# Attention scores of a graph and transformer kernel as three fp32r products of high and low parts

## The chip, the cores and the metric

The kernel runs on one core of one Trainium2 chip. The metric is device time of one execution, in microseconds, as the median of several runs. The engines are named as in the profile: PE (TensorE matmul), PEld (its weight loads), DVE (VectorE), ACT (ScalarE), POOL (GpSimd) and SP (SyncE, which issues the weight transfers).

## What is computed

Two stages run one after the other on 256 tokens of 768 features: a graph attention network (two layers, 8 heads and 1 head), and a transformer of 4 layers. The change is in the attention of the transformer, which has 12 heads of 64 features:

```python
for i in range(L):                                   # L = 4
    nx = t5_layer_norm(h, ln1[i])
    q = (nx @ attn_q[i]).reshape(b, s, H, DK)        # H = 12, DK = 64
    k = (nx @ attn_k[i]).reshape(b, s, H, DK)
    v = (nx @ attn_v[i]).reshape(b, s, H, DK)
    scores = jnp.einsum('bqhd,bkhd->bhqk', q, k) + bias
    attn = jax.nn.softmax(scores, axis=-1)
    ctx = jnp.einsum('bhqk,bkhd->bqhd', attn, v).reshape(b, s, H * DK)
    ...
```

Behind this come the output projection, a second norm and a feed-forward part (with 8 experts in every second layer). All is fp32.

## The kernel before

**Products.** Nearly all matrix products are made of three fp32r products: each operand is kept as a high part (the value rounded to fp32r) and a low part (the rest), and the product is high x high + high x low + low x high, summed in PSUM (`split3`, `by_features`, `by_tokens`). Only the products inside attention, scores and context, and the transposes are plain fp32.

**Weights.** They come as slabs of 128 x 2304, one transfer each, into a ring of 4 slots (`RING`). For each slab ACT writes the high part (`split_pos` in the ACT program, line 414, a copy of the whole slab) and DVE the low part (line 737, or in halves by `split_half`, line 749). ACT's copy into a slot waits until PE has used up the slab that was in the slot before: it waits for `slab_used` to reach the slab's number less 3. PE raises `slab_used` once for each slab, at the last product that reads it. In a layer, with p0 as its first slab, p0 holds the queries of heads 0 to 5, p0+1 the keys, p0+2 the values; p0+3, p0+4 and p0+5 hold the same for heads 6 to 11; p0+6 and p0+7 are the output projection. So the copy of p0+7 waits for PE's last use of p0+3.

**Features.** PE makes queries and keys in 12 pieces `feature(n)` of 128 features by 256 tokens: n = 0 to 2 are queries from p0, 3 to 5 keys from p0+1, 6 to 8 queries from p0+3, 9 to 11 keys from p0+4. Each is 18 fp32r matmuls of 256 columns into one PSUM bank. DVE's `evict(n)` (line 1157) multiplies the piece by a row of norms and writes it to `qT` or `kT`; `qk_ready` counts these.

**Attention of a pair of heads.** `scores(ly, j)` on PE makes the scores of heads 2j and 2j+1, which lie on partitions 0 to 63 and 64 to 127 of piece j of queries and of keys: for each of two blocks of 128 queries and each head, one fp32 product. DVE takes bias and maximum (`scores_max`, line 1069), ACT the exponentials (`scores_exp`, line 608), DVE divides by the sum (`scores_norm`), PE transposes (`turn_probs`, line 1548), ACT copies to `probT` (`probT_copy`, line 617), PE multiplies by the values (`context(ly, first, n)` for n pairs, line 1562), ACT and DVE split the context into `hid_hi` and `hid_lo` (`context_high`, line 621, and `context_low`, line 1087).

**Order.** The order of every engine is written out by hand, layer by layer, and each engine works strictly in it. In PE's order the attention steps stand between features and values, which have no need of them.

Of the kernel before, what the change touches and what calls it, by code (L numbers as in the profile page):

```python
# [60 lines left out]
FEATURE_BANK = (0, 1, 2, 7, 0, 1, 1, 7, 0, 1, 7, 0)  # L61
# [28 lines left out]
def build(nc, x, src, dst, slabs, avec, a2, b1c, b2, ln1c, ln2c, lnf, rel, ident_in,  # L90
          iota_in, buckets_in, earlier_in, out):
    with ExitStack() as ctx:
        def sb(name, shape, dt=F32):
            return ctx.enter_context(nc.sbuf_tensor(name, shape, dt))

        def sem(name):
            return ctx.enter_context(nc.semaphore(name))
# [62 lines left out]
        lnf_sb = sb("lnf_sb", [P, D])  # L160
        qT = sb("qT", [P, KC, N])
        kT = sb("kT", [P, KC, N])
        v_nat = sb("v_nat", [P, NB, D])
# [22 lines left out]
        cw = sb("cw", [P, NB, NE])  # L186
# [64 lines left out]
        qk_ready = sem("qk_ready")  # L251
        v_part = sem("v_part")
# [45 lines left out]
        def halves(b):  # L298
            return bank[b][:, :].rearrange("p (c n) -> p c n", c=2)
# [102 lines left out]
        def _(act):  # L402
# [14 lines left out]
            def split_pos(it, pos):  # L417
                split(*divmod(pair_slab(it, pos), RING), *slab_shape(pos))
# [205 lines left out]
            for it in range(L // 2):  # L624
                for par in range(2):
# [14 lines left out]

                    split_pos(it, p0 + 2)
                    split_pos(it, p0 + 3)
                    split_pos(it, p0 + 4)
                    scores_exp(ly, 0)
# [3 lines left out]
                    value_copy(1)  # L648
                    probT_copy(ly, 0)
                    split_pos(it, p0 + 6)  # L650
                    probT_copy(ly, 1)
                    scores_exp(ly, 2)
                    context_high(ly, 0, 2)
                    split_pos(it, p0 + 7)
                    probT_copy(ly, 2)
                    context_high(ly, 2, 1)
                    scores_exp(ly, 3)
                    scores_exp(ly, 4)
                    split_pos(it, p0 + 8)
                    value_copy(2)  # L660
# [66 lines left out]
        def _(dve):  # L727
# [410 lines left out]
            for it in range(L // 2):  # L1138
                for par in range(2):
# [9 lines left out]
                    def evict(n):  # L1149

                        slab, c = divmod(n, 3)
                        if c < 2:
                            dve.wait_ge(qk_part, ly * 8 + (2 * slab + c + 1))
                        else:
                            dve.wait_ge(slab_used, pair_slab(it, p0 + slab + slab // 2 + 1))
                        t = kT if slab % 2 else qT
                        nc.vector.tensor_tensor(t[:, 3 * (slab // 2) + c, :], bank[FEATURE_BANK[n]][:, 0:N],
                                                rms_row[:, :], ALU.mult).then_inc(qk_ready, 1)

                    for n in range(3):  # L1160
                        evict(n)
                    split_pos(it, p0 + 2)
                    evict(3)
                    split_half(it, p0 + 3, 0)
                    evict(4)
                    split_half(it, p0 + 3, 1)
                    evict(5)
                    scores_max(ly, 0)
                    scores_max(ly, 1)
                    split_half(it, p0 + 4, 0)  # L1170
                    scores_norm(ly, 0)
# [3 lines left out]
                    split_half(it, p0 + 5, 0)  # L1175
                    evict(7)
                    split_half(it, p0 + 5, 1)
                    scores_max(ly, 2)
                    context_low(ly, 0, 2)
                    scores_norm(ly, 2)  # L1180
                    evict(8)
                    evict(9)
                    split_half(it, p0 + 6, 0)
                    split_half(it, p0 + 6, 1)
                    evict(10)
                    context_low(ly, 2, 1)
                    scores_max(ly, 3)
                    scores_max(ly, 4)
                    evict(11)
                    scores_norm(ly, 3)  # L1190
                    split_half(it, p0 + 7, 0)
# [88 lines left out]
        def _(pe):  # L1280
# [244 lines left out]
            def scores(ly, j):  # L1525

                if j == 4:
                    pe.wait_ge(pT_ready, ly * H + 6)
                elif j >= 2:
                    pe.wait_ge(max_ready, ly * H + (2, 6, None, 8)[j - 2])  # L1530
                pe.wait_ge(qk_ready, ly * 12 + (j + 4 if j < 3 else j + 7))
                for qb in range(NB):
                    for b in range(2):
                        rows = slice(b * DK, (b + 1) * DK)
                        last = nc.tensor.matmul(halves(SCORE_BANK[j] + b)[:, qb, :],
                                                qT[rows, j, qb * P:(qb + 1) * P], kT[rows, j, :],
                                                start=True, stop=True)
                        if qb == NB - 1:
                            last.then_inc(s_full, 1)
# [36 lines left out]
            for it in range(L // 2):  # L1576
                for par in range(2):
# [302 lines left out]
```

## Time and profile before

| | us |
|---|---|
| median of 3 runs | 679.97 |
| lowest and highest run | 679.54, 680.38 |
| profiled execution | 680.25 |
| its span, first to last instruction | 678.6 |
| PE busy (4322 matmuls) | 659.7 |
| DVE busy | 496.0 |
| ACT busy | 387.4 |

The four transformer layers begin at about 299, 380, 486 and 566 us. Times in the rows below are microseconds from the span's start, of layer 0 unless said. A matmul's duration includes its way through the array, so matmuls overlap; what counts is the time from one start to the next.

### The profile page before, as it was taken

The page shows a single profiled execution, that of the slowest core. Times are in us where ns is not written, and L with a number is a line of the kernel's source. Part 1 is how long each engine was busy: PE and PEld are TensorE (multiplying, and loading weights), DVE is VectorE, ACT ScalarE, POOL GpSimd, SP SyncE. Part 2 cuts the span into 40 slices and gives each one's busy share as a digit, 9 for nine tenths or more (in the row PEclk, how much of TensorE's full clock was granted, in tenths as well). Part 3 has the DMA queues.
Part 4 walks back from the last instruction along what each step waited for, and adds up shares of the span by engine and source line. Part 5 has one row for each costly group of instructions (what it writes and reads, how often), then busy time and mean ns, then how long its engine had stood idle before and what let it go on. Part 6 is the DMA issues. An engine that isn't in the chain of part 4 may idle for free.

```text
span 678.6 us, 11417 instructions
## 1 busy us (share of the span) xinstructions
PE 659.7 (97%) x4322; PEld 613.3 (90%) x4322; DVE 496.0 (73%) x1181; ACT 387.4 (57%) x700; POOL 16.4 (2%) x31
## 2 busy tenths in 40 slices
PE   8999999999999999999999999999999999999994
PEld 6899999999999998889888998889998889988894
DVE  6997869596777877778675787648686757876493
ACT  3334645637474747246674866557576747665561
POOL 1000000000000000020000000000000000000000
PEclk9999999999999999999999999999999999999998
DMA  8835344463726333345441243304554422343001
GB/s 338 283 118 187 140 187 162 163 239 120 261 105 251 137 120 139 141 161 211 132 188 72 71 159 141 140 18 141 209 211 145 175 71 80 150 141 141 17 1 46
DMA packets 15121, 100.29 MB, mean 148 GB/s; under 512 B 2485, under 2 KB 2658, under 8 KB 5986
## 3 DMA queue, kind: packets, MB, share of 16 engines
q1 hardware_dynamic: 12032, 89.18, 36.2%
q0 software_dynamic: 1936, 9.86, 3.7%
q10 hardware_dynamic: 1106, 0.61, 0.4%
q8 instruction: 31, 0.51, 0.3%
q14 instruction: 16, 0.13, 0.1%
HBM read 98.83 MB, written 0.81 MB: 147 GB/s over the span
## 4 chain that ended last, share of the span: by engine, by line
issue 58%; PE 28%; DVE 9%; ACT 4%; POOL 1%; ACTq 0%; POOLq 0%; DVEq 0%
PE bank L1283 6%; PE bank L1285 6%; PE bank L1284 6%; PE bank L1407 4%; DVE w_lo L737 3%; PE bank L1452 1%; PE bank L1441 1%; ACT w_hi L414 1%; ACT elu L465 1%; PE bank L1307 1%; PE bank L1304 1%; PE bank L1302 1%; ACT elu L470 1%; POOL rs_out L364 1%; DVE prod L796 1%
## 5 line engine op out<-in xcount | busy, mean ns | idle before, releaser
L414 ACT ACTIVATE w_hi<-raw 128x2304 fp32r<-128x2304 f32 (+3 forms) x77 | 154.9, 2032 | 11.2 <-PE bank L1307 7.3
L737 DVE TENSOR_TENSOR w_lo<-raw,w_hi 128x2304 fp32r<-128x2304 f32 (+3 forms) x57 | 136.7, 2400 | 13.8 <-ACT w_hi L414 11.6
L1283 PE MATMUL bank<-w_hi,act_hi 128*128 128x384 f32 x306 | 105.4, 345 | 3.8 <-DVE w_lo L737 1.5
L1285 PE MATMUL bank<-w_hi,act_lo 128*128 128x384 f32 x306 | 102.4, 335 | 0.0
L1284 PE MATMUL bank<-w_lo,act_hi 128*128 128x384 f32 x306 | 102.3, 334 | 0.0
L1283 PE MATMUL bank<-act_hi,w_hi 128*128 128x256 f32 x336 | 97.7, 291 | 0.0
L1284 PE MATMUL bank<-act_lo,w_hi 128*128 128x256 f32 x336 | 94.9, 282 | 0.0
L1285 PE MATMUL bank<-act_hi,w_lo 128*128 128x256 f32 x336 | 94.9, 282 | 0.0
L1283 PEld LDWEIGHTS bank<-act_hi,w_hi 128*128 128x128 f32 x336 | 64.1, 191 | 2.9 <-issue 2.9
L608 ACT ACTIVATE prob<-prob,nmax 128x256 f32<-128x256 f32 x96 | 47.6, 498 | 30.8 <-DVE nmax L1069 30.8
L1284 PEld LDWEIGHTS bank<-act_lo,w_hi 128*128 128x128 f32 x336 | 64.2, 191 | 0.0
L1285 PEld LDWEIGHTS bank<-act_hi,w_lo 128*128 128x128 f32 x336 | 64.2, 191 | 0.0
L1283 PEld LDWEIGHTS bank<-w_hi,act_hi 128*128 128x128 f32 x306 | 57.5, 188 | 6.7 <-DVE w_lo L737 1.9
L1284 PEld LDWEIGHTS bank<-w_lo,act_hi 128*128 128x128 f32 x306 | 57.5, 188 | 0.2
L1285 PEld LDWEIGHTS bank<-w_hi,act_lo 128*128 128x128 f32 x306 | 57.4, 188 | 0.0
L1302 PE MATMUL bank<-w_hi,hid_hi 128*128 128x384 f32 x162 | 55.9, 345 | 0.0
L1304 PE MATMUL bank<-w_lo,hid_hi 128*128 128x384 f32 x162 | 54.3, 335 | 0.0
L749 DVE TENSOR_TENSOR w_lo<-raw,w_hi 128x1152 fp32r<-128x1152 f32 x40 | 53.7, 1350 | 0.0
L1283 PE MATMUL bank<-w_hi,hid_hi 128*128 128x384 f32 x150 | 50.8, 339 | 0.0
L1285 PE MATMUL bank<-w_hi,hid_lo 128*128 128x384 f32 x150 | 50.2, 335 | 0.0
L1284 PE MATMUL bank<-w_lo,hid_hi 128*128 128x384 f32 x150 | 50.1, 334 | 0.0
L1069 DVE CUSTOM_DVE_ANT_0 prob<-bank,bias 128x256 f32<-128x256 f32 x96 | 34.5, 420 | 15.3 <-issue 15.3
(200 smaller groups left out, 1201.9 us busy)
## 6 DMA issues: line engine op xcount, KB each, us to landing
raw<-in_slabs SPq DMA_DIRECT2D x71, 1152.0 KB, 5.2
av<-in_avec POOLq DMA_DIRECT2D x8, 768.0 KB, 4.4
bias<-dist_dram POOLq DMA_DIRECT2D x1, 2304.0 KB, 9.8
raw<-in_slabs SPq DMA_DIRECT2D x2, 672.0 KB, 3.9
raw<-in_slabs SPq DMA_DIRECT2D x2, 576.0 KB, 7.0
res<-in_x SPq DMA_DIRECT2D x2, 384.0 KB, 3.6
av<-in_a POOLq DMA_DIRECT2D x1, 768.0 KB, 4.6
out<-v_nat SPq DMA_DIRECT2D x2, 384.0 KB, 2.3
```

The costliest lines, as they stand in the source:

```text
L364: nc.gpsimd.tensor_tensor(rs_out[:, :], rs_in[:, :], minus_half[:, :], ALU.pow)\
L414: nc.scalar.activation(w_hi[0:rows, r, 0:n], raw[0:rows, r, 0:n], ACT.Copy)\
L608: nc.scalar.activation(prob[:, b, qb, :], prob[:, b, qb, :], ACT.Exp, scale=-1.0, bias=nmax[:, b, qb:qb + 1], accum_out=psums[:, b, qb:qb ...
L737: nc.vector.tensor_tensor(w_lo[0:rows, r, 0:n], raw[0:rows, r, 0:n], w_hi[0:rows, r, 0:n].bitcast(F32), ALU.subtract)\
L749: ins = nc.vector.tensor_tensor(w_lo[:, r, at], raw[:, r, at], w_hi[:, r, at].bitcast(F32), ALU.subtract)
L1069: ins = nc.vector.tensor_tensor_reduce(out=prob[:, b, qb, :], in0=halves(SCORE_BANK[j] + hd % 2)[:, qb, :], in1=bias[:, hd, back], scale=- ...
L1283: nc.tensor.matmul(to, a_hi, b_hi, start=start, stop=False)
L1284: nc.tensor.matmul(to, a_hi, b_lo, start=False, stop=False)
L1285: return nc.tensor.matmul(to, a_lo, b_hi, start=False, stop=stop)
L1302: nc.tensor.matmul(to, a_hi[:, c, tok], part(w_hi, r, c, 0, HALF), start=start and c == 0, stop=False)
L1304: nc.tensor.matmul(to, a_hi[:, c, tok], part(w_lo, r, c, 0, HALF), start=False, stop=False)
L1407: last = nc.tensor.matmul(halves(banks[p])[:, c, :], h_nat[:, buf, s, (2 * p + c) * P:(2 * p + c + 1) * P], gpT[:, buf, s, :], start=s == ...
```

## The change

Queries and keys are no longer kept as fp32 in `qT` and `kT`, but as a high and a low part each. DVE's `evict(n)` writes the piece, times the row of norms, to one of two tiles `qk`; ACT's new `feature_high(n)` copies it to the high part (`q_hi` or `k_hi`), and DVE's new `feature_low(n)` subtracts that from it into the low part. `q_hi` and `q_lo` are the tiles `hid_hi` and `hid_lo`, whose piece j is free until the context of pair j is written. `evict` waits until the low part of the piece two places earlier is done, since it uses the same tile `qk`. PE's `scores` waits for low parts (`qk_lo_ready`) and makes three fp32r products for each block of queries and head, the two heads taking turns at each.

Feature 8 moves behind features 9 and 10 in PE's order, and so in the order of the evictions (`FEATURE_ORDER`); two halves of slab splits move on DVE. `qT` and `kT` stay for the feed-forward part; a small tile `cw` shares its place with `rank`.

```diff
-FEATURE_BANK = (0, 1, 2, 7, 0, 1, 1, 7, 0, 1, 7, 0)
+FEATURE_BANK = (0, 1, 2, 7, 0, 1, 1, 7, 7, 0, 1, 0)
+FEATURE_ORDER = (0, 1, 2, 3, 4, 5, 6, 7, 9, 10, 8, 11)
...
+        q_hi, q_lo = hid_hi, hid_lo
+        qk = sb("qk", [P, 2, N])
...
+                    def feature_high(n):
+                        slab, c = divmod(n, 3)
+                        place = FEATURE_ORDER.index(n)
+                        act.wait_ge(qk_ready, ly * 12 + place + 1)
+                        t = k_hi if slab % 2 else q_hi
+                        nc.scalar.activation(t[:, 3 * (slab // 2) + c, :], qk[:, place % 2, :], ACT.Copy)\
+                            .then_inc(qk_hi_ready, 1)
...
                     split_pos(it, p0 + 2)
+                    for n in range(3):
+                        feature_high(n)
                     split_pos(it, p0 + 3)
+                    feature_high(3)
+                    feature_high(4)
                     split_pos(it, p0 + 4)
+                    feature_high(5)
...
                     value_copy(1)
+                    feature_high(6)
                     probT_copy(ly, 0)
                     split_pos(it, p0 + 6)
+                    feature_high(7)
                     probT_copy(ly, 1)
...
-                        t = kT if slab % 2 else qT
-                        nc.vector.tensor_tensor(t[:, 3 * (slab // 2) + c, :], bank[FEATURE_BANK[n]][:, 0:N],
+                        place = FEATURE_ORDER.index(n)
+                        if ly or place >= 2:
+                            dve.wait_ge(qk_lo_ready, ly * 12 + place - 1)
+                        nc.vector.tensor_tensor(qk[:, place % 2, :], bank[FEATURE_BANK[n]][:, 0:N],
                                                 rms_row[:, :], ALU.mult).then_inc(qk_ready, 1)
...
+                    def feature_low(n):
...
+                        dve.wait_ge(qk_hi_ready, ly * 12 + place + 1)
+                        hi, lo = (k_hi, k_lo) if slab % 2 else (q_hi, q_lo)
+                        at = 3 * (slab // 2) + c
+                        nc.vector.tensor_tensor(lo[:, at, :], qk[:, place % 2, :], hi[:, at, :].bitcast(F32),
+                                                ALU.subtract).then_inc(qk_lo_ready, 1)
...
-                    for n in range(3):
-                        evict(n)
+                    evict(0)
+                    evict(1)
+                    feature_low(0)
+                    evict(2)
+                    feature_low(1)
                     split_pos(it, p0 + 2)
...
-                pe.wait_ge(qk_ready, ly * 12 + (j + 4 if j < 3 else j + 7))
+                pe.wait_ge(qk_lo_ready, ly * 12 + (4, 5, 6, 9, 10, 12)[j])
                 for qb in range(NB):
-                    for b in range(2):
-                        rows = slice(b * DK, (b + 1) * DK)
-                        last = nc.tensor.matmul(halves(SCORE_BANK[j] + b)[:, qb, :],
-                                                qT[rows, j, qb * P:(qb + 1) * P], kT[rows, j, :],
-                                                start=True, stop=True)
-                        if qb == NB - 1:
-                            last.then_inc(s_full, 1)
+                    for n, (q, k) in enumerate(((q_hi, k_hi), (q_hi, k_lo), (q_lo, k_hi))):
+                        for b in range(2):
+                            rows = slice(b * DK, (b + 1) * DK)
+                            last = nc.tensor.matmul(halves(SCORE_BANK[j] + b)[:, qb, :],
+                                                    q[rows, j, qb * P:(qb + 1) * P], k[rows, j, :],
+                                                    start=n == 0, stop=n == 2)
+                            if qb == NB - 1 and n == 2:
+                                last.then_inc(s_full, 1)
...
                     context(ly, 0, 2)
                     pe.wait_ge(v_ready, ly * 4 + 2)
-                    feature(8)
+                    feature(9)
                     evicted(7)
-                    feature(9)
+                    feature(10)
                     turn_probs(ly, 2)
                     evicted(8)
-                    feature(10)
+                    feature(8)
                     context(ly, 2, 1)
                     scores(ly, 3)
```

How the rows of ACT stand in the middle of a layer, from the context of pairs 0 and 1 (`hid_hi<-bank` of 512 columns) to that of pair 2 (256 columns). `w_hi<-raw` is the split of slab p0+7. Before:

```order
L621 ACTIVATE hid_hi<-bank 128x512
L414 ACTIVATE w_hi<-raw 128x2304
L617 ACTIVATE probT<-bank 128x512 x2
L621 ACTIVATE hid_hi<-bank 128x256
L608 ACTIVATE prob,psums<-prob,nmax 128x256 x8
```

After:

```order
L629 ACTIVATE hid_hi<-bank 128x512
L422 ACTIVATE w_hi<-raw 128x2304
L655 ACTIVATE k_hi<-qk 128x256 x2
L625 ACTIVATE probT<-bank 128x512 x2
L655 ACTIVATE hid_hi<-qk 128x256
L629 ACTIVATE hid_hi<-bank 128x256
L616 ACTIVATE prob,psums<-prob,nmax 128x256 x8
```

The high parts of features 9 and 10 stand between the split of p0+7 and the copies of `probT` for pair 2, that of feature 8 (`hid_hi<-qk`) behind these copies; the split itself keeps its place.

The rows of DVE at the same place, from the division of the last head of pair 2 (`prob<-prob,prec`) to the context of pair 2. `w_lo<-raw,w_hi` of 1152 columns is half the split of p0+6. Before:

```order
L1081 TENSOR_SCALAR prob<-prob,prec 128x256 x2
L1157 TENSOR_TENSOR qT<-bank,rms_row 128x256
L1157 TENSOR_TENSOR kT<-bank,rms_row 128x256
L749 TENSOR_TENSOR w_lo<-raw,w_hi 128x1152 x2
L1157 TENSOR_TENSOR kT<-bank,rms_row 128x256
L1087 TENSOR_TENSOR hid_lo<-bank,hid_hi 128x256
```

After:

```order
L1109 TENSOR_SCALAR prob<-prob,prec 128x256 x2
L1187 TENSOR_TENSOR qk<-bank,rms_row 128x256
L777 TENSOR_TENSOR w_lo<-raw,w_hi 128x1152
L1197 TENSOR_TENSOR k_lo<-qk,k_hi 128x256
L1187 TENSOR_TENSOR qk<-bank,rms_row 128x256
L777 TENSOR_TENSOR w_lo<-raw,w_hi 128x1152
L1197 TENSOR_TENSOR k_lo<-qk,k_hi 128x256
L1187 TENSOR_TENSOR qk<-bank,rms_row 128x256
L1115 TENSOR_TENSOR hid_lo<-bank,hid_hi 128x256
```

The three evictions here, of features 8, 9 and 10 before, are now of 9, 10 and 8, and the low part of feature 9 stands ahead of the eviction of feature 10.

## Rows read from the trace of the kernel before

**Rows 1.** The page, part 1: busy us (share of the span) and instructions

```profile
PE 659.7 (97%) x4322; PEld 613.3 (90%) x4322; DVE 496.0 (73%) x1181; ACT 387.4 (57%) x700; POOL 16.4 (2%) x31
```

**Rows 2.** Timeline of PE, 311.5 to 314.1: start, duration, line, operation, count

```profile
311.53 0.28 PE L1284 MATMUL bank<-act_lo,w_hi 128*128 128x256 f32 x1
311.65 0.28 PE L1285 MATMUL bank<-act_hi,w_lo 128*128 128x256 f32 x1
311.86 2.00 PE L1535 MATMUL bank<-kT,qT 64*128 64x256 f32 x16
313.78 0.44 PE L1283 MATMUL bank<-w_hi,act_hi 128*128 128x384 f32 x1
```

**Rows 3.** Timeline of ACT, three stretches between 303 and 334: idle time and releaser behind

```profile
303.62 6.15 ACT L414 ACTIVATE w_hi<-raw 128x2304 fp32r<-128x2304 f32 x3
313.84 0.51 ACT L608 ACTIVATE prob<-prob,nmax 128x256 f32<-128x256 f32 x1 [4.06 <-DVE nmax L1069]
...
322.92 1.09 ACT L617 ACTIVATE probT<-bank 128x512 f32<-128x512 f32 x2 [0.67 <-PE bank L1548]
323.89 2.13 ACT L414 ACTIVATE w_hi<-raw 128x2304 fp32r<-128x2304 f32 x1
325.94 1.09 ACT L617 ACTIVATE probT<-bank 128x512 f32<-128x512 f32 x2
...
331.78 2.13 ACT L414 ACTIVATE w_hi<-raw 128x2304 fp32r<-128x2304 f32 x1 [0.97 <-PE bank L1285]
```

**Rows 4.** Timeline of DVE, 305 to 323

```profile
305.02 1.08 DVE L1157 TENSOR_TENSOR qT<-bank,rms_row 128x256 f32<-128x256 f32 x3
306.02 2.55 DVE L737 TENSOR_TENSOR w_lo<-raw,w_hi 128x2304 fp32r<-128x2304 f32 x1
...
322.48 0.42 DVE L1157 TENSOR_TENSOR qT<-bank,rms_row 128x256 f32<-128x256 f32 x1 [0.60 <-PE bank L1285]
```

**Rows 5.** The line of the scores: duration ns min/median/max, first and last start

```profile
L1535 PEld LDWEIGHTS bank<-kT,qT x192: 182/187/187, 311.9 to 617.8; 64*128 64x128 f32 x192
L1535 PE MATMUL bank<-kT,qT x192: 376/376/480, 311.9 to 618.0; 64*128 64x256 f32 x192
```

**Rows 6.** Timeline of the weight loads, 312.17 to 312.20

```profile
312.18 0.19 PEld L1535 LDWEIGHTS bank<-kT,qT 64*128 64x128 f32 x2
```

**Rows 7.** The tile hid_hi: two instructions of the experts with the new shapes

```profile
L706 ACT ACTIVATE hid_hi<-qT x12: 417/418/420, 467.5 to 658.3; 128x256 fp32r<-128x256 f32 x12
L1245 DVE TENSOR_TENSOR hid_lo<-qT,hid_hi x12: 414/419/425, 468.1 to 658.8; 128x256 fp32r<-128x256 f32 x12
```

**Rows 8.** Timeline of PE, three stretches between 327 and 337

```profile
327.34 2.00 PE L1562 MATMUL bank<-probT,v_nat 128*64 128x256 f32 x16
329.26 0.38 PE L1283 MATMUL bank<-act_hi,w_hi 128*128 128x256 f32 x1
...
331.40 0.28 PE L1285 MATMUL bank<-act_hi,w_lo 128*128 128x256 f32 x1
...
336.58 0.28 PE L1285 MATMUL bank<-act_hi,w_lo 128*128 128x256 f32 x1
336.79 0.44 PE L1562 MATMUL bank<-probT,v_nat 128*64 128x256 f32 x2
```

**Rows 9.** The line of ACT's splits: what ended its idle time, us and times

```profile
  PE bank L1285: 3.9, 4
```

**Rows 10.** Timeline of PE, 271.5, between the two stages

```profile
271.53 0.44 PE L1283 MATMUL bank<-w_hi,act_hi 128*128 128x384 f32 x1 [1.54 <-DVE w_lo L737]
```

**Rows 11.** Stretches: length, PE busy (count), granted clock, DMA share, GB/s

```profile
268.00:273.00 5.00, 3.46 (x20) 1.00 0.10 15
669.50:672.50 3.00, 0.00 (x0) 1.00 0.00 0
673.00:676.00 3.00, 0.00 (x0) 0.50 0.33 131
```

More of the change, by code:

```diff
@@ L160, in build @@
         lnf_sb = sb("lnf_sb", [P, D])
+        with ExitStack() as kctx:
+            k_hi = kctx.enter_context(nc.sbuf_tensor("k_hi", [P, KC, N], F32R))
+            k_lo = kctx.enter_context(nc.sbuf_tensor("k_lo", [P, KC, N], F32R))
+        q_hi, q_lo = hid_hi, hid_lo
         qT = sb("qT", [P, KC, N])
         kT = sb("kT", [P, KC, N])
+        qk = sb("qk", [P, 2, N])
         v_nat = sb("v_nat", [P, NB, D])
@@ L185, in build @@
         gden = sb("gden", [P, NB])
-        cw = sb("cw", [P, NB, NE])
+        cw = rank
         bank = [ctx.enter_context(nc.psum_tensor(f"bank{b}", [P, 512], F32)) for b in range(8)]
@@ L251, in build @@
         qk_ready = sem("qk_ready")
+        qk_hi_ready = sem("qk_hi_ready")
+        qk_lo_ready = sem("qk_lo_ready")
         v_part = sem("v_part")
@@ L654, in _ @@
                     split_pos(it, p0 + 7)
+                    feature_high(9)
+                    feature_high(10)
                     probT_copy(ly, 2)
+                    feature_high(8)
                     context_high(ly, 2, 1)
@@ L659, in _ @@
                     split_pos(it, p0 + 8)
+                    feature_high(11)
                     value_copy(2)
@@ L1155, in evict @@
                             dve.wait_ge(slab_used, pair_slab(it, p0 + slab + slab // 2 + 1))
-                        t = kT if slab % 2 else qT
-                        nc.vector.tensor_tensor(t[:, 3 * (slab // 2) + c, :], bank[FEATURE_BANK[n]][:, 0:N],
+                        place = FEATURE_ORDER.index(n)
+                        if ly or place >= 2:
+                            dve.wait_ge(qk_lo_ready, ly * 12 + place - 1)
+                        nc.vector.tensor_tensor(qk[:, place % 2, :], bank[FEATURE_BANK[n]][:, 0:N],
                                                 rms_row[:, :], ALU.mult).then_inc(qk_ready, 1)
-                    for n in range(3):
-                        evict(n)
+                    def feature_low(n):
+                        slab, c = divmod(n, 3)
+                        place = FEATURE_ORDER.index(n)
+                        dve.wait_ge(qk_hi_ready, ly * 12 + place + 1)
[8 more added lines that the diff above has]
+                    feature_low(1)
                     split_pos(it, p0 + 2)
                     evict(3)
+                    feature_low(2)
+                    evict(4)
+                    feature_low(3)
+                    feature_low(4)
                     split_half(it, p0 + 3, 0)
-                    evict(4)
-                    split_half(it, p0 + 3, 1)
                     evict(5)
                     scores_max(ly, 0)
+                    feature_low(5)
                     scores_max(ly, 1)
+                    split_half(it, p0 + 3, 1)
+                    scores_norm(ly, 0)
                     split_half(it, p0 + 4, 0)
-                    scores_norm(ly, 0)
                     scores_norm(ly, 1)
@@ L1175, in _ @@
                     split_half(it, p0 + 5, 0)
+                    feature_low(6)
                     evict(7)
                     split_half(it, p0 + 5, 1)
+                    feature_low(7)
                     scores_max(ly, 2)
@@ L1180, in _ @@
                     scores_norm(ly, 2)
-                    evict(8)
                     evict(9)
                     split_half(it, p0 + 6, 0)
+                    feature_low(9)
+                    evict(10)
                     split_half(it, p0 + 6, 1)
-                    evict(10)
+                    feature_low(10)
+                    evict(8)
                     context_low(ly, 2, 1)
                     scores_max(ly, 3)
+                    feature_low(8)
                     scores_max(ly, 4)
@@ L1190, in _ @@
                     scores_norm(ly, 3)
+                    feature_low(11)
                     split_half(it, p0 + 7, 0)
```

## Prediction

> **What bounds the kernel now.** The first view is the share of busy time: PE is busy for 97% of the span, DVE for 73%, ACT for 57% [rows 1]. A share alone would not show that PE is the bound inside attention, so the second view is PE's order in time. Features follow each other with starts 0.12 us apart, and the two score calls stand between them with no pause but that of the switch: the last feature matmul starts at 311.65, the scores at 311.86, the next product at 313.78 [rows 2]. PE never waits for data there; ACT and DVE wait for PE [rows 3, 4]. So whatever shortens PE's own list is gained in full, and whatever makes PE wait is paid in full.
>
> **What the scores cost, and what the new form costs.** A call scores(j) holds 4 fp32 products, each recorded as two matmuls: 192 records for 96 products [rows 5]. Two calls are 16 records in the 1.92 us from 311.86 to 313.78 [rows 2]. One record lasts 376 ns [rows 5], and two weight loads of 0.19 us start within the same 0.03 us [rows 6], so the two heads, on different halves of the rows, run side by side. Taking off about 0.2 us for entering and leaving, a pair of records takes 1.72 / 8 = 0.215 us, and a call 4 x 0.215 = 0.86 us.
>
> The new call has 12 fp32r products, 6 pairs. The trace has no fp32r product on 64 rows. The nearest row is the full-height fp32r product with the same 256 columns, starts 0.12 us apart [rows 2]. If the heads run side by side as now, a call is 6 x 0.12 = 0.72 us, a gain of 0.14; if not, 12 x 0.12 = 1.44 us, a loss of 0.58. The best case is half the fp32 pair's 0.215, since a fp32 product is recorded as two: 6 x 0.107 = 0.64, a gain of 0.22. I take 0.14, because the fp32 records show the heads side by side and the change keeps them on the same rows and in separate banks. With 6 calls in each of 4 layers that is **24 x 0.14 = 3.4 us gained** (0.85 in a layer).
>
> **What the split adds off PE.** Every layer gets 12 copies on ACT and 12 subtractions on DVE. The same shapes take 418 ns and 419 ns [rows 7]; in a row three DVE instructions of that size take 1.08 us [rows 4], so each costs about 0.33 us: 4 us more for each engine and layer. Both engines have that much idle time: ACT waits 4.06 us in one place alone [rows 3]. As load it costs nothing. The cost is in order: both engines work strictly in the written order, and the chain evict (DVE), high (ACT), low (DVE) now stands behind slab splits of 2.1 us. With a ring of two tiles qk, the third evict also waits for the first low. I followed this chain through a layer and looked for the places where PE would arrive first.
>
> *Start.* ACT runs the split of p0+2 from 303.62, three splits in 6.15 us, each about 2.01 us from the next [rows 3]. high(0) is free at 305.64, low(0) at 306.1, evict(2) moves from 305.7 to about 306.6, and the split of p0+2 on DVE from 306.02 [rows 4] to 307.2. Then evict(3) 309.7, low(2) 310.0, evict(4) 310.5, low(3) 310.8 to 311.2. PE wants scores(0) at 311.86 [rows 2], so 0.5 us is left: no cost. Scores(1) needs low(4), done at 311.8, 0.9 us ahead.
>
> *context(0, 2).* DVE reaches evict(6) about 0.5 us later than at 322.48 [rows 4], since six lows (2 us) eat its idle time. ACT's copy of probT for pair 0 now stands behind high(6) and slips from 322.92 to about 323.8; behind it come the split of p0+6, high(7) and the copies of pair 1, from 325.94 [rows 3] to about 327.15, 1.2 us later. PE, 0.4 us early by then, has the first pair's context (about 0.96 of the 1.92 us from 327.34 to 329.26 [rows 8]) as cover. The old slack, from the end of the copies at 327.03 to 327.34, was 0.3. So it waits 1.2 + 0.4 - 0.3 - 0.96, about **0.4 us a layer** (0 to 0.6).
>
> *context(2, 1): the place that decides.* ACT's split of p0+7 needs the ring slot of slab p0+3, which feature(8) is the last to read. In the trace ACT idles 0.97 us for exactly that: the last matmul of feature(8) starts at 331.40, the split at 331.78 [rows 3, 8]. Then PE still has features 9 and 10 and the turn of pair 2, some 5 us, as cover. The change makes feature(8) the last of the three and leaves the split of p0+7 where it was, ahead of high(9), high(10) and the copies of probT. So nothing of these starts before PE has finished feature(8), and PE's next step, context(2, 1), needs the copies. Counted from the start of feature(8)'s last matmul: 0.38 to the split [rows 3, 8]; 2.02 for the split; high(9) 0.42 and 0.05 to DVE; low(9) 0.34; evict(10), which stands behind low(9) on DVE, 0.42; 0.05 to ACT and high(10) 0.32; two copies 1.09 [rows 3]; 0.14 to PE. The sum is 5.23 us. Now it is 336.79 - 336.58 = 0.21 [rows 8]. **PE waits 5.0 us more in each layer.** The lower end is 4.5, if PE gets through one head while the other head's copy runs. Nothing wins it back later: DVE sits at low(9) and ACT at the split while PE works, and their lists move behind PE's.
>
> All four layers show this place alike (the waits of ACT for feature(8) sum to 3.9 us in 4 times [rows 9]).
>
> **The sum** for a layer is -0.85 + 0.4 + 5.0 = +4.55 us, for four +18.2. The profiled execution took 680.25 us, 678.6 of it span; 698.45 follows, or 698.2 on the scale of the median 679.97.
>
> **The clock.** The longest idle time of PE inside the program is 1.54 us [rows 10], and the granted clock over 268 to 273 stays 1.00 (2.4 GHz). At the end PE issues nothing from 669.5 on; the clock is 1.00 up to 672.5 and 0.50 (1.2 GHz) from 673 [rows 11]. The new pause lies between these two cases. A fall makes what comes next, context(2, 1) and two score calls (1.0 and 1.9 us now), take up to twice as long: 0 to 2.9 us. I take 2 us and one fall in the four pauses: **+2.0, 700.2 us**. With no fall it is 698.2, with four 706.2. The Trainium skill, TensorE: Matmul & The Clock Gate, section "HAM oscillation", says against this change that gaps between bursts of matmuls send the array back to its low clock, once for each gap. By that rule alone it would be 706; the trace agrees for the long gap at the end and shows a short one that did no harm.
>
> **Rivals.**
> 1. *The heads take turns.* If fp32r products of two row halves don't overlap, a call costs 1.44 us, 0.72 more than I take, 17.3 us in all: 717.5 us. For it: each product has a load of 128 columns of its own, and the full-height row of 0.12 can't tell whether load or product sets it. Against it: the loads of the two heads stand side by side now [rows 6]. The Trainium skill, same page, section "LDWEIGHTS (loading the stationary operand)", gives a load its time by its columns, whatever the rows; from its formula, 128 columns at 1.2 GHz, twelve loads in series would take an estimated 1.28 us, and the kernel about 714. Its Part 3 lets loads overlap where the row groups differ, and there the trace agrees. Chance 8%.
> 2. *The clock falls in every pause*, because all are alike: 706 us, up to 710. Chance 18%.
> 3. *Faster: PE doesn't wait.* If the slot of p0+7 were free before feature(8), ACT would split at 331 and the chain would end before PE comes. The 3.4 us stay: 676.6 us. It decides at a chain shorter than PE's cover. Against it: the split started 0.38 us after feature(8)'s last matmul [rows 3, 8]. Chance 4%. In between, with only small waits eating the gain (0.4 to 0.9 us a layer), about 680: chance 3%.
>
> **How the numbers follow.** The forecast (pause, heads side by side, up to two falls) has 67%: 700.2 us. The bounds: a pause of 4.5, no wait at context(0, 2) and pairs at 0.107 give 4 x (4.5 - 1.3) = 12.8, or 692.8 us; four falls with the upper waits give 707 to 710. A range from 693.5 to 708 leaves out rivals 1 and 3, the case in between and the top of rival 2. A measurement of this kernel can tell about 0.2% from no change; so faster 4%, within 3%, slower 93%.
>
> **What would show it.** Right: in each layer a pause of PE of 4 to 5 us ahead of the matmuls of probT and v_nat, ended by ACT's copy of probT; ACT's split just ahead of it, released by PE; DVE idle until ACT's high part; score calls of 12 matmuls in about 0.9 us with entry and exit. Wrong in the term of the products: such calls at 1.6 us. Wrong in the clock: a granted clock of 1.00 throughout, or one that falls four times. Wrong altogether: no pause there, or ACT's split of p0+7 starting before feature(8) ends.

## The result and the profile after

| | before | changed |
|---|---|---|
| median, us (4 runs each) | 679.75 | 706.3 |
| lowest and highest, us | 679.13, 680.38 | 705.99, 707.43 |
| span of the profiled execution, us | 678.6 | 704.3 |

The ratio is 1.0393, with a 95% interval of 1.0375 to 1.0411: the change makes the kernel 26.55 us slower. 700.2 was forecast, in a range of 693.5 to 708.

The page of the changed kernel, part 1 and two groups of part 5 (columns as in [rows 1]; in part 5: busy us, mean ns, idle us ahead of the group and what ended most of it). L422 is ACT's split of slabs, L1616 PE's context:

```profile
PE 667.3 (95%) x4418; PEld 620.4 (88%) x4418; DVE 511.0 (73%) x1229; ACT 403.8 (57%) x748; POOL 16.4 (2%) x31
...
L422 ACT ACTIVATE w_hi<-raw 128x2304 fp32r<-128x2304 f32 (+3 forms) x77 | 155.6, 2031 | 31.3 <-PE bank L1338 23.9
...
L1616 PE MATMUL bank<-probT,v_nat 128*64 128x256 f32 x192 | 32.1, 431 | 18.1 <-ACT probT L625 17.6
```

Against [rows 1], PE's share falls from 97% to 95% although it has 96 more matmuls. DVE and ACT are busy 15.0 and 16.4 us longer: 48 instructions each at about 0.33 us. The two groups hold the message: PE idles 17.6 us ahead of its context for ACT's copy of `probT`, and ACT idles 23.9 us for a product of PE, where before it was 3.9 [rows 9].

**The place.** PE's timeline in the middle of layer 0, as [rows 8] show it before (some rows left out):

```profile
336.51 0.28 PE L1338 MATMUL bank<-act_hi,w_lo 128*128 128x256 f32 x1
341.19 2.36 PE L1616 MATMUL bank<-probT,v_nat 128*64 128x256 f32 x8 [4.40 <-ACT probT L625]
343.48 0.58 PE L1589 MATMUL bank<-k_hi,hid_hi 64*128 64x256 f32 x2
343.86 0.41 PE L1589 MATMUL bank<-k_lo,hid_hi 64*128 64x256 f32 x2
344.07 0.41 PE L1589 MATMUL bank<-k_hi,hid_lo 64*128 64x256 f32 x2
...
344.68 0.28 PE L1589 MATMUL bank<-k_hi,hid_lo 64*128 64x256 f32 x2
344.79 0.29 PE L1589 MATMUL bank<-k_hi,hid_hi 64*128 64x256 f32 x2
```

From the start of the last feature matmul (now of feature(8)) to that of context(2, 1) it is 4.68 us; before it was 0.21 [rows 8]. All four layers have the same 4.68.

ACT and then DVE at the same place:

```profile
336.89 2.12 ACT L422 ACTIVATE w_hi<-raw 128x2304 fp32r<-128x2304 f32 x1 [5.97 <-PE bank L1338]
338.92 0.40 ACT L655 ACTIVATE k_hi<-qk 128x256 fp32r<-128x256 f32 x1
340.14 0.42 ACT L655 ACTIVATE k_hi<-qk 128x256 fp32r<-128x256 f32 x1 [0.82 <-DVE qk L1187]
340.46 1.06 ACT L625 ACTIVATE probT<-bank 128x512 f32<-128x512 f32 x2
```

```profile
339.35 0.43 DVE L1197 TENSOR_TENSOR k_lo<-qk,k_hi 128x256 fp32r<-128x256 f32 x1 [4.59 <-ACT k_hi L655]
```

This is the chain of the prediction, link by link: ACT idles 5.97 us in its split of p0+7 until feature(8) is through, 0.38 behind the last matmul's start; then comes the split, high(9), low(9) on DVE (which had idled 4.59 us for it), the eviction of feature 10, high(10), and at last the copies. While PE finishes its features, both helpers stand still, ACT from 330.91 on and DVE from 334.76; while they work, PE stands still.

**The clock.** Stretches of the changed kernel (length, busy us and count of PE, PEld, DVE, ACT, POOL, granted clock, DMA share, GB/s), the pause and what follows in layer 0, the end of the pause in layer 1, then the stretches at the low clock in layers 1, 2 and 3:

```profile
336.75:341.15 4.40, 0.04 (x1) 0.00 (x0) 1.80 (x3) 3.44 (x5) 0.00 (x0) 1.00 0.00 0
341.20:344.60 3.40, 3.40 (x18) 2.11 (x20) 1.27 (x4) 1.13 (x3) 0.00 (x0) 0.50 0.64 206
...
423.30:426.50 3.20, 0.03 (x1) 0.00 (x0) 0.61 (x2) 2.43 (x2) 0.00 (x0) 1.00 0.00 0
426.55:433.30 6.75, 5.57 (x34) 4.09 (x35) 4.04 (x16) 2.97 (x8) 0.00 (x0) 0.50 0.48 175
...
539.20:546.00 6.80, 5.81 (x35) 4.33 (x36) 4.09 (x17) 3.15 (x10) 0.00 (x0) 0.50 0.50 175
628.00:631.30 3.30, 3.30 (x20) 2.29 (x20) 1.02 (x3) 0.88 (x3) 0.00 (x0) 0.50 0.71 226
```

The granted clock falls to 0.50 (1.2 GHz) in all four layers, but not at the same point. In layers 0 and 3 it is 1.00 through the pause and falls as PE starts again (341.19 and 627.74). In layers 1 and 2 it is down by 426.55 and 539.20, while PE starts again only at 427.73 and 540.19. While it is low, PE's rows read double: context(2, 1) from 341.19 to 343.48 takes 2.29 us where it took about 1.0, and pairs of score products start 0.21 us apart at 343.86, but 0.11 at 344.68, with the clock back at 1.00.

**The calls and the first context.** PE's timeline at the two score calls ([rows 2] before), and at context(0, 2) ([rows 8] before):

```profile
311.37 0.28 PE L1338 MATMUL bank<-act_hi,w_lo 128*128 128x256 f32 x1
311.58 0.39 PE L1589 MATMUL bank<-k_hi,hid_hi 64*128 64x256 f32 x2
311.81 0.28 PE L1589 MATMUL bank<-k_lo,hid_hi 64*128 64x256 f32 x2
...
313.19 0.45 PE L1336 MATMUL bank<-w_hi,act_hi 128*128 128x384 f32 x1
...
326.58 2.69 PE L1616 MATMUL bank<-probT,v_nat 128*64 128x256 f32 x16
329.20 0.39 PE L1336 MATMUL bank<-act_hi,w_hi 128*128 128x256 f32 x1
```

Two calls take 1.61 us where they took 1.92: 0.155 us less for each, with the heads side by side. context(0, 2) takes 2.62 us instead of 1.92: a wait of 0.70 inside it. ACT's rows tell for what:

```profile
324.74 2.13 ACT L422 ACTIVATE w_hi<-raw 128x2304 fp32r<-128x2304 f32 x1
326.76 0.41 ACT L655 ACTIVATE hid_hi<-qk 128x256 fp32r<-128x256 f32 x1
327.06 1.08 ACT L625 ACTIVATE probT<-bank 128x512 f32<-128x512 f32 x2
```

The copies of pair 1 start at 327.06, behind the split of p0+6 and high(7), and PE is there at 326.58 already.

### The profile page after: what moved, and what is told of

The parts are those of the page before. It is cut to its first block, busy times and chain, and to the rows that moved or that the text cites. A ratio compares the mean times of both kernels' runs of the same rounds, so it can differ in the third digit from the quotient of the medians.

```text
span 704.3 us, 11748 instructions
## 1 busy us (share of the span) xinstructions
PE 667.3 (95%) x4418; PEld 620.4 (88%) x4418; DVE 511.0 (73%) x1229; ACT 403.8 (57%) x748; POOL 16.4 (2%) x31
## 4 chain that ended last, share of the span: by engine, by line
issue 59%; PE 25%; DVE 9%; ACT 4%; POOL 1%; DMA 1%; ACTq 0%; POOLq 0%; DVEq 0%
PE bank L1336 6%; PE bank L1338 6%; PE bank L1337 6%; PE bank L1460 3%; DVE w_lo L765 2%; PE bank L1505 1%; ACT w_hi L422 1%; ACT elu L473 1%; DMA idx_i<-in_dst 1%; PE bank L1360 1%; PE bank L1357 1%; PE bank L1355 1%; ACT elu L478 1%; POOL rs_out L372 1%; DVE prod L824 1%
## 5 line engine op out<-in xcount | busy, mean ns | idle before, releaser
L422 ACT ACTIVATE w_hi<-raw 128x2304 fp32r<-128x2304 f32 (+3 forms) x77 | 155.6, 2031 | 31.3 <-PE bank L1338 23.9
L1616 PE MATMUL bank<-probT,v_nat 128*64 128x256 f32 x192 | 32.1, 431 | 18.1 <-ACT probT L625 17.6
```

The source lines that it names most:

```text
L422: nc.scalar.activation(w_hi[0:rows, r, 0:n], raw[0:rows, r, 0:n], ACT.Copy)\
L1616: last = nc.tensor.matmul(halves(CTX_BANK)[b * DK:(b + 1) * DK, j - first, :], v_nat[:, kb, hd * DK:(hd + 1) * DK], probT[:, hd % PB, kb, ...
```

## The experiments

The runs below are compared by their medians and by the length of the four layers, from the transposes of `spread` (L1625, L1571 before) that open a layer to those of the next, and to the last matmul in layer 3. Each ratio is to the kernel before on the same chip, whose medians were 679.7 to 680.1.

| kernel | layer 0 | layer 1 | layer 2 | layer 3 | sum less before | median us |
|---|---|---|---|---|---|---|
| before | 80.53 | 105.53 | 80.53 | 99.61 | 0 | 679.75 |
| changed | 86.52 | 112.49 | 87.53 | 105.68 | +26.0 | 706.3 |
| split late | 80.67 | 105.40 | 80.66 | 99.48 | 0.0 | 680.01 |
| old order of features | 80.70 | 105.73 | 80.71 | 99.79 | +0.7 | 680.71 |
| PE kept busy | 85.12 | 110.11 | 85.08 | 104.19 | +18.3 | 698.5 |
| head by head | 87.73 | 111.70 | 87.08 | 106.89 | +27.2 | 705.91 |
| split in the middle | 83.53 | 110.13 | 86.25 | 102.65 | +16.4 | 696.93 |
| copies first | 79.55 | 104.59 | 79.57 | 98.63 | -3.9 | 675.95 |
| the same, fp32 call | 80.53 | 105.53 | 80.53 | 99.63 | 0.0 | 679.5 |
| the same, equal rows | 83.56 | 108.58 | 83.59 | 102.67 | +12.2 | 692.26 |
| the same, short pause | 81.06 | 106.07 | 81.08 | 100.12 | +2.1 | 682.09 |

The theory after the result: the place of one instruction, ACT's split of p0+7, makes the pauses, and the clock that falls behind them makes the rest. Its rivals: the new order of features does harm by itself, or the added work does.

**1. The split behind what the pause waits for.**

```diff
-                    split_pos(it, p0 + 7)
                     feature_high(9)
                     feature_high(10)
                     probT_copy(ly, 2)
                     feature_high(8)
                     context_high(ly, 2, 1)
+                    split_pos(it, p0 + 7)
```

> One edit of the changed kernel: on ACT the split of slab p0+7 moves from ahead of the high parts of features 9 and 10 to behind the context of pair 2. Theory (order): PE's pause of 4.68 us ahead of context(2, 1) comes from that place alone, so it goes in all four layers, the granted clock stays 1.00, and 679 us follow: 680 of before, less 24 calls x 0.15 us, plus 0.7 us a layer for the wait that is left in context(0, 2). Rival (load): the 24 added instructions a layer on ACT and DVE make PE late wherever they stand; then a pause of 2 us or more stays at context(2, 1) or right behind it, and 690 us or more are measured.

Measured: 680.01 us, ratio to the kernel before 1.0004 (0.9994 to 1.0014). PE's timeline at the place, some rows left out:

```profile
335.49 0.28 PE L1338 MATMUL bank<-act_hi,w_lo 128*128 128x256 f32 x1
335.70 1.26 PE L1616 MATMUL bank<-probT,v_nat 128*64 128x256 f32 x8
336.89 0.39 PE L1589 MATMUL bank<-k_hi,hid_hi 64*128 64x256 f32 x2
```

The pause is gone (0.21 us from start to start), and with it every fall of the clock: 26.3 us come back by moving one line. All that stays of the change is as long as the kernel before, which leaves a question: where do the calls' gains go? By the rows of this run context(0, 2) still takes 2.63 us, 0.71 over 1.92, and context(2, 1) takes 1.19 (335.70 to 336.89), 0.17 over the 1.02 that it takes without a wait (338.56 to 339.58 in experiment 6). So a layer has -0.98 + 0.71 + 0.17 = -0.10 us (0.98 is six calls at the 0.163 of experiment 6), and layers 1 and 3 measure -0.13. Layers 0 and 2 are 0.27 longer than that; by the rows all of that has come by the end of the turn of pair 5: counted from the layer's first transposes, PE enters it 0.13 to 0.15 later than in layers 1 and 3 and takes 0.12 longer over it.

**2. The old order of the features, the split where the change has it.** Features 8, 9, 10 on PE, in the evictions, high and low parts:

```diff
-                    feature(9)
+                    feature(8)
                     evicted(7)
-                    feature(10)
+                    feature(9)
                     turn_probs(ly, 2)
                     evicted(8)
-                    feature(8)
+                    feature(10)
                     context(ly, 2, 1)
```

> The changed kernel with features 8, 9 and 10 in the order of the kernel before, on PE, in the evictions and in the parts (scores of pairs 3 and 4 wait for one piece more); ACT's split of p0+7 stays where it is. Theory (order): with feature 8 first, the split has its slot 5 us earlier, so the pause goes here too: 677 to 680 us, clock 1.00. Rival (load): 690 us or more. If only one of this run and of the run with the late split loses its pause, the place of the split and the place of feature 8 are not one and the same cause.

Measured: 680.71 us, ratio 1.0015 (1.0006 to 1.0025). Here too there is no pause and no fall. The price of this order is a wait of PE inside the score calls, for the low part of feature 10:

```profile
337.81 0.28 PE L1589 MATMUL bank<-k_hi,hid_lo 64*128 64x256 f32 x2
338.25 0.38 PE L1589 MATMUL bank<-k_hi,hid_hi 64*128 64x256 f32 x2 [0.16 <-DVE k_lo L1197]
```

Neither the order of features nor the place of the split makes the pause alone; only both together put feature(8), the split and the copies into one row. The rival that the added work is the cost of the 26 us falls with both runs, as both carry all of it.

**3. PE kept busy in the pause.** This takes the clock's fall away and leaves the pause: products of the identity with itself, whose result nobody reads, stand ahead of context(2, 1).

```diff
                     feature(8)
+                    pe.wait_ge(ctx_lo_ready, ly * (H // 2) + 2)
+                    keep_busy(18)
                     context(ly, 2, 1)
```

> The changed kernel, with 18 matmuls of the identity put on PE ahead of context(2, 1), into a bank that is free there: PE still can't go on before ACT's copies, but it isn't idle. Theory: the four falls of the granted clock come from PE's idleness, and cost 26.0 - 4 x (4.47 + 0.70 - 0.93) = 9 us; they go, the pause stays: 697 us, clock 1.00. Rival: the clock falls for another reason, or a fall costs little; then 705 to 707 us, with falls as before.

Measured: 698.5 us, ratio to before 1.0276 (1.0259 to 1.0293). PE's timeline (a part), then the granted clock behind the place:

```profile
336.63 0.28 PE L1338 MATMUL bank<-act_hi,w_lo 128*128 128x256 f32 x1
336.75 4.18 PE L1343 MATMUL bank<-ident 128*128 128x128 f32 x36
341.32 1.47 PE L1616 MATMUL bank<-probT,v_nat 128*64 128x256 f32 x8 [0.38 <-ACT probT L625]
342.72 0.38 PE L1589 MATMUL bank<-k_hi,hid_hi 64*128 64x256 f32 x2
```

```profile
341.20:344.60 3.40, 3.28 (x34) 2.56 (x35) 2.27 (x11) 1.32 (x4) 0.00 (x0) 1.00 0.57 176
```

The wait from feature(8) to the context is as long as before, 4.69 us, but nothing falls: 706.3 - 698.5 = 7.8 us is the clock's share of the loss. By layers it is 1.40, 2.38, 2.45 and 1.49 us, more where the low clock lasted longer. The run also shows the second half of the pause's price, which the low clock hid: context(2, 1) takes 1.40 us (341.32 to 342.72), 0.38 over its usual 1.02, since the copy of the pair's second head is still running.

**4. The products head by head.** The two heads no longer alternate: three products of one head, then three of the other.

```diff
-                    for n, (q, k) in enumerate(((q_hi, k_hi), (q_hi, k_lo), (q_lo, k_hi))):
-                        for b in range(2):
-                            rows = slice(b * DK, (b + 1) * DK)
+                    for b in range(2):
+                        rows = slice(b * DK, (b + 1) * DK)
+                        for n, (q, k) in enumerate(((q_hi, k_hi), (q_hi, k_lo), (q_lo, k_hi))):
```

> The changed kernel, with the three products of one head in a row and then those of the other, in place of turns. Theory (PE starts products in the written order, and only neighbours on different rows overlap): of 12 products of a call 3 overlap with their neighbour, 9 x 0.116 in place of 6 x 0.116 us, so a call takes 0.35 us more and the kernel 8 us more, 714 us. Rival (PE takes products of the other rows ahead, as the paired records of the fp32 products let one think): the call stays at 0.70 us, 705 to 707 us.

Measured: 705.91 us, ratio to before 1.0379 (1.0362 to 1.0397), no different from the changed kernel. Rows of the two calls:

```profile
311.90 0.40 PE L1589 MATMUL bank<-k_hi,hid_hi 64*128 64x256 f32 x2
...
312.24 0.29 PE L1589 MATMUL bank<-k_hi,hid_lo 64*128 64x256 f32 x2
...
313.52 0.45 PE L1336 MATMUL bank<-w_hi,act_hi 128*128 128x384 f32 x1
```

The same products of the two heads, three instructions apart in the program, still start together (x2, 10 ns apart in the trace), and the calls, 311.90 to 313.52, take 1.62 us as before. So the theory of this experiment falls, and the alternation, a named part of the change, makes no difference to the time.

**5. A shorter pause.** The split one place later, between high(10) and the copies.

```diff
-                    split_pos(it, p0 + 7)
                     feature_high(9)
                     feature_high(10)
+                    split_pos(it, p0 + 7)
                     probT_copy(ly, 2)
```

> The changed kernel with the split of p0+7 one place later on ScalarE, between the high part of feature 10 and the copies of probT of pair 2. The split still waits for feature 8, but what stands behind it ahead of context(2,1) is shorter: the split of 2.13 us and the copies, about 3.2 to 3.4 us from start to start in place of 4.68. The pauses alone: 680.25 + 4 x (3.4 - 0.2 + 0.7 - 0.93) = 692.1. Theory A (a pause of PE costs a fall of the clock only from some length on, and 3.3 us is below it): 692, granted clock 1.00 throughout. Theory B (it falls here too): 692 + 8 = 700, with granted clock 0.50 behind the pauses.

Measured: 696.93 us, ratio 1.0240 (1.0224 to 1.0256), between the two theories. The pause from start to start is 3.13 us (336.91 to 340.04) in every layer:

```profile
336.91 0.28 PE L1338 MATMUL bank<-act_hi,w_lo 128*128 128x256 f32 x1
340.04 1.26 PE L1616 MATMUL bank<-probT,v_nat 128*64 128x256 f32 x7 [2.85 <-ACT probT L625]
```

Stretches from about the end of the pause on in layers 0, 1 and 2 of this kernel (layer 3 reads 1.00 as layer 0):

```profile
340.00:345.00 5.00, 4.96 (x48) 4.23 (x49) 2.99 (x19) 2.83 (x10) 0.00 (x0) 1.00 0.30 125
...
424.00:427.20 3.20, 3.20 (x19) 2.15 (x19) 0.42 (x1) 0.60 (x2) 0.00 (x0) 0.50 0.32 132
...
533.20:539.90 6.70, 6.20 (x37) 4.71 (x38) 2.64 (x16) 2.94 (x10) 0.00 (x0) 0.50 0.27 114
```

The clock fell in layers 1 and 2 and not in 0 and 3. Layers 0 and 3 are 3.0 us longer than before, layers 1 and 2 4.6 and 5.7, so these falls cost 1.6 and 2.7 us. So neither theory holds for all four layers. Why equal pauses end differently stays open.

**6. The copies of `probT` first, and what a call is worth.** On top of experiment 1, what waited there is moved ahead: on ACT the copies of pairs 0, 1 and 2 stand ahead of the high parts of features 6, 7 and 10; on DVE two low parts go one place back.

```diff
                     value_copy(1)
-                    feature_high(6)
                     probT_copy(ly, 0)
+                    feature_high(6)
                     split_pos(it, p0 + 6)
-                    feature_high(7)
                     probT_copy(ly, 1)
+                    feature_high(7)
...
                     feature_high(9)
-                    feature_high(10)
                     probT_copy(ly, 2)
+                    feature_high(10)
...
-                    feature_low(7)
                     scores_max(ly, 2)
+                    feature_low(7)
...
                     scores_norm(ly, 3)
-                    feature_low(11)
                     split_half(it, p0 + 7, 0)
+                    feature_low(11)
```

> The version with the split of p0+7 late (680.0) still loses three things in each layer that the rows name: a wait of 0.69 us inside context(0,2), where the copies of probT of pair 1 stand behind the split of p0+6 and the high part of feature 7 on ScalarE; 0.17 us at context(2,1), where the copies of pair 2 stand behind the high part of feature 10; and 0.13 us at the turn of pair 5 in layers 0 and 2, where VectorE comes late to the maxima of pair 5. Here ScalarE makes the copies of pairs 0, 1 and 2 ahead of the high parts of features 6, 7 and 10, VectorE makes the low part of feature 7 behind the maxima of pair 2, and half of the split of p0+7 ahead of the low part of feature 11. Theory (the calls' gain of 0.93 us a layer is real and was eaten by these waits): 680.0 - 4 x (0.69 + 0.17) - 2 x 0.13 = 676.3, ratio about 0.995, with context(0,2) back at 1.9 us. Rival (one copy that has to wait for VectorE is only replaced by the next): 679 to 680, with the wait at another place in PE's order.

Measured: 675.95 us, ratio to before 0.9935 (0.9922 to 0.9949): faster than both kernels. context(0, 2) is back at 1.92 us (its start and the next product's, PE's timeline):

```profile
329.12 2.00 PE L1616 MATMUL bank<-probT,v_nat 128*64 128x256 f32 x16
331.04 0.39 PE L1336 MATMUL bank<-act_hi,w_hi 128*128 128x256 f32 x1
```

Every layer is 0.94 to 0.98 us shorter than before. The profiled execution of this kernel took 678.64 us and isn't typical: its clock was at 0.50 for a stretch at the program's start. Hence the layers, and the median.

The same kernel with one fp32 product of the high parts for each head and block (the low parts are made, but left out of the scores):

```diff
-                    for n, (q, k) in enumerate(((q_hi, k_hi), (q_hi, k_lo), (q_lo, k_hi))):
-                        for b in range(2):
+                    for b in range(2):
...
+                        last = nc.tensor.matmul(halves(SCORE_BANK[j] + b)[:, qb, :],
+                                                q_hi[rows, j, qb * P:(qb + 1) * P].bitcast(F32),
+                                                k_hi[rows, j, :].bitcast(F32),
+                                                start=True, stop=True)
```

> The same order, but each score is one fp32 product of the high parts alone in place of three fp32r products: the low parts are made and left out of the product. So only the call itself differs from the version before. Theory (a call is 0.155 us shorter with three fp32r products, 24 calls, all on the path): 3.7 us slower than that version, about 680.0. Rival (the shorter call only ends in a longer wait of PE behind it): within 0.7 us of that version.

Measured: 679.5 us, ratio to before 0.9997 (0.9988 to 1.0006). Two calls take 1.92 us again:

```profile
310.99 2.00 PE L1588 MATMUL bank<-k_hi,hid_hi 64*128 64x256 f32 x16
312.91 0.44 PE L1336 MATMUL bank<-w_hi,act_hi 128*128 128x384 f32 x1
```

The pair of runs separates the parts of the change. Its layers are those of the kernel before to 0.02 us, although ACT and DVE do all the added work: that work costs nothing in this order. What the call brings is the difference, 3.9 us by layers and 3.55 by medians, 0.163 or 0.148 us for each of 24 calls.

**7. Are the heads side by side because of their rows?** In the kernel of experiment 6 the second head reads the rows of the first.

```diff
-                            rows = slice(b * DK, (b + 1) * DK)
+                            rows = slice(0, DK)
```

> The version with the copies first (675.95), but the products of the second head of a pair read the rows of the first: all twelve products of a call lie on partitions 0 to 63 of queries and keys. The scores of the second head are not computed; the number and the shape of the instructions stay. Theory (two products run at once because they lie on different halves of the rows, whatever order they are written in): here they cannot, so a call takes 6 x 0.116 = 0.70 us longer, 24 calls on the path: 676 + 16.7 = 692.7. Rival (a product of 64 rows simply takes half as long to follow the next, wherever its rows lie): 676.

Measured: 692.26 us, ratio to before 1.0186 (1.0167 to 1.0205), 16.3 us over experiment 6, where 16.7 was expected. PE's timeline of the two calls, parts:

```profile
310.91 0.50 PE L1589 MATMUL bank<-k_hi,hid_hi 64*128 64x256 f32 x2
311.25 0.40 PE L1589 MATMUL bank<-k_lo,hid_hi 64*128 64x256 f32 x2
311.48 0.40 PE L1589 MATMUL bank<-k_hi,hid_lo 64*128 64x256 f32 x2
...
313.93 0.44 PE L1336 MATMUL bank<-w_hi,act_hi 128*128 128x384 f32 x1
```

Two products now take 0.23 us (311.25 to 311.48) where a pair took 0.12, and the two calls 3.02 us. A product of 64 rows here costs as much as one of 128; the second head's product comes free only if it lies on the other half of the rows. Whether its weight load or the product itself sets the 0.12 us, no run separates.

**8. A pause of 1.5 us.** In the kernel of experiment 6 the split stands ahead of high(10), so that scores(4), not the context, waits for the chain.

```diff
                     feature_high(9)
                     probT_copy(ly, 2)
+                    split_pos(it, p0 + 7)
                     feature_high(10)
                     feature_high(8)
                     context_high(ly, 2, 1)
-                    split_pos(it, p0 + 7)
```

> The version with the copies first, but the split of p0+7 stands directly behind the copies of probT of pair 2, ahead of the high part of feature 10. The context of pair 2 is not held up, but the split waits for feature 8 and keeps back the high and so the low part of feature 10, which scores(4) needs. ScalarE: split from about 338.6 to 340.8, high part to 341.1, low part on VectorE to 341.5, where PE comes to scores(4) at 340.4: a pause of about 1.2 us in each layer. Theory (a short pause costs its length and no fall of the clock): 676 + 4 x 1.2 = 680.8, granted clock 1.00 behind it. Rival (any pause here is followed by a fall, as those of 4.7 us were): 681 + 8 = 689.

Measured: 682.09 us, ratio to before 1.0031 (1.0017 to 1.0045). The pause (PE's timeline) and the clock behind it:

```profile
336.77 0.28 PE L1589 MATMUL bank<-k_hi,hid_lo 64*128 64x256 f32 x2
338.26 0.38 PE L1589 MATMUL bank<-k_hi,hid_hi 64*128 64x256 f32 x2 [1.21 <-DVE k_lo L1197]
```

```profile
338.30:342.00 3.70, 3.70 (x34) 3.57 (x35) 2.94 (x19) 2.33 (x9) 0.00 (x0) 1.00 0.24 99
```

1.49 us from start to start (about 1.2 was expected), no fall, and each layer is 1.5 us longer than in experiment 6: such a pause costs about its length.

## Why the forecast came close, and where it missed

**The pause: right in place and cause, a little too large.** "The place that decides" was context(2, 1), and the rows show the chain in the order in which the prediction follows it. 5.0 us a layer was the term. The changed kernel shows 4.68 - 0.21 = 4.47, the lower end that the prediction gave for a copy running beside the other head's work; with the clock held up the second head's copy costs 0.38 more (experiment 3), 4.85 together.

**context(0, 2): right in mechanism, too small.** 0.4 us was taken with an upper end of 0.6; it measured 0.70. Its sum was 1.2 + 0.4 - 0.3 - 0.96. Counted from the layer's first transposes (302.92 before, 302.65 after), the copies of pair 1 start 1.39 us later, not 1.2 (325.94 and 327.06), and PE comes 0.49 us earlier, not 0.4 (327.34 and 326.58): 0.62 with the same cover; the last 0.08 is not traced.

**The scores: right, a little too small.** 0.14 us a call was taken, 0.155 measured by the timeline and 0.163 by the two runs of experiment 6 (3.9 / 24). The heads are side by side, and rival 1 (717.5) fell; experiment 7 shows that its price of 17.3 us was nearly right: heads that take turns cost 16.3 us.

**The added work at nothing: right as load.** The kernel with the fp32 call carries all of it and has the layers of the kernel before. It costs only where the order puts it ahead of something PE wants, as the prediction said.

**The sum of these terms** was +4.55 us a layer. Without falls it measured 4.85 + 0.70 - 0.98 = 4.57, and the layers of experiment 3 give 18.3 / 4 = 4.58; 698.2 was forecast without a fall on the scale of the median, 698.5 came. That this sum fits so closely is luck: its errors (-0.15, +0.30, -0.13) cancelled.

**The clock: here the forecast missed.** The step was "2 us and one fall in the four pauses". The price of 2 us was right: 7.8 us for four, 1.4 to 2.45 each. The count was wrong: the clock fell in all four layers, which is rival 2 at 706, given 18%, and one of the prediction's own signs of being wrong in the clock. Nothing in its rows led to one: [rows 10] show 1.54 us without a fall, and in [rows 11] PE stands idle from 669.5 on, with the clock at 1.00 up to 672.5 and down by 673, 3.5 us later. The pause forecast for every layer, 5.0 us, is longer than that stretch, so these rows spoke for four falls rather than for one. 706.3 lies in the range because the range had been drawn to take in most of rival 2, not because this step was right.

The Trainium skill, TensorE: Matmul & The Clock Gate, section "HAM oscillation — how this bites in real kernels", says that a kernel whose bursts of matmuls are parted by waits is put back on its low clock at every such wait. For the pauses of 4.68 us the trace agrees, four times in four. The shorter pauses of experiments 5 and 8 show less: 3.13 us went with a fall in two layers of four, 1.49 us with none.

## What to carry to other kernels

Before new work is put into an engine's order, look for the instruction in that list that waits for another engine, and see on which side of it the new work and its consumers fall: moving one such split by five places was worth 26 us here. A pause of PE can cost more than its length. Compare it with the longest pause in the trace that left the clock up and the shortest that did not; between the two, price the clock's fall for none of the pauses and for all, and let the range hold both, since equal pauses need not end alike (experiment 5). And when a gain doesn't show, look for the next wait behind it: 3.9 us appeared only after the copies that PE waits for stood ahead of the conversions that can wait.

## What was not expected of the hardware

PE does not keep two products on different halves of the rows in the order in which they are written: in experiment 4 products three instructions apart in the program start 10 ns apart, and the calls take 1.62 us as with alternation. That each engine works strictly in its written order, as the part on the kernel before has it, does not hold for PE here. The Trainium skill, TensorE: Matmul & The Clock Gate, "Part 3: Packing small matmuls — row/col tiling", lets matmuls of different row groups overlap but has them start and end strictly in the order of the program; the first agrees with the runs here, the second doesn't, and the measurement decides. With the rows alike, each product takes its own 0.12 us (experiment 7).

Three lengths of pause gave three outcomes of the granted clock: 4.68 us four falls in four, 3.13 us two in four, 1.49 us none. The fall does not wait for PE's next start: in the changed kernel it came with that start in layers 0 and 3, and about 1 us ahead of it in layers 1 and 2. Either way its cost lies behind the pause, in rows that look like slower matmuls.
